# Letting the copy and the product of the first half of turned attention heads wait for their own half only

**Trace summary.** One profiled execution on the slowest core, in us unless ns is written; L12 is line 12 of the kernel. 1 busy time (PEld: TensorE's weight loads), 2 busy tenths in 40 slices (PEclk: granted clock), 3 DMA queues, 4 the chain that ended last, 5 costly groups with the idle time before them and its releaser, 6 DMA issues. The chain is left out here.

```text
span 9662.9 us, 77894 instructions
## 1 busy us (share of the span) xinstructions
PE 5829.8 (60%) x19923; PEld 3107.2 (32%) x19923; DVE 5121.2 (53%) x14388; ACT 3420.5 (35%) x6461; POOL 6468.8 (67%) x6274
## 2 busy tenths in 40 slices
PE   6566565665669865664646100898868976600487
PEld 6533232333335422332223000343324544400254
DVE  4234444444446565565656588444458865510676
ACT  0045353444423343443434011343435643300244
POOL 6667777777777577777777777774750027777466
PEclk7578787887779977887868555999989988855799
DMA  5854332232369733332322222222325532222343
GB/s 141 121 153 118 100 101 91 96 98 90 100 171 261 212 94 95 93 104 87 100 89 92 73 80 74 71 70 54 77 57 168 167 107 74 70 50 52 101 154 117
DMA packets 1079024, 1020.09 MB, mean 106 GB/s; under 512 B 646271, under 2 KB 701965, under 8 KB 1066033
## 3 DMA queue, kind: packets, MB, share of 16 engines
q1 hardware_dynamic: 805822, 882.52, 28.9%
q0 software_dynamic: 200480, 130.29, 7.7%
q10 hardware_dynamic: 72275, 2.32, 0.9%
HBM read 492.60 MB, written 599.31 MB: 113 GB/s over the span
## 5 line engine op out<-in xcount | busy, mean ns | idle before, releaser
L756 POOL DMA_INDIRECT gathered<-u,place_of_source x1564 | 1651.8, 1056 | 513.5 <-issue 475.5
L756 POOL DMA_INDIRECT gathered<-hop,place_of_source x1564 | 1612.7, 1031 | 506.1 <-issue 475.8
L791 DVE TENSOR_TENSOR weighted<-gathered,bank 128x512 f32<-128x512 f32 (+1 forms) x490 | 335.4, 684 | 1596.2 <-DMA gathered<-hop,place_of_source 776.7
L805 DVE SCALAR_TENSOR_TENSOR sums<-sums,same_as_before,weighted 128x64 f32<-128x64 f32 x3510 | 984.0, 280 | 98.4 <-DVE weighted L791 39.7
L756 POOL DMA_INDIRECT gathered<-x,row_of_source x782 | 808.0, 1033 | 299.3 <-issue 233.8
L818 DVE SCALAR_TENSOR_TENSOR first_node_sum<-sums,ends_first,first_node_sum 128x64 f32<-128x64 f32 x2786 | 774.1, 278 | 6.4 <-DVE sums L805 4.9
L519 PE MATMUL bank<-dense_a,center 128*128 128x512 f32 x588 | 427.1, 817 | 411.6 <-DVE dense_a L543 278.5
L519 PE MATMUL bank<-dense_tmp,mean 128*128 128x512 f32 x980 | 549.2, 679 | 42.5 <-ACT dense_tmp L528 41.1
L2546 POOL DMA_INDIRECT out_dram<-lane_out,node_to_write x392 | 386.6, 986 | 273.0 <-ACT lane_out L2465 166.8
L756 POOL DMA_INDIRECT pair<-h_sage,row_of_source x391 | 405.2, 1036 | 219.3 <-issue 118.9
L756 POOL DMA_INDIRECT gathered<-y,place_of_source x391 | 404.5, 1035 | 190.6 <-issue 118.9
(11 more groups left out here) (518 smaller groups left out, 14563.7 us busy)
## 6 DMA issues: line engine op xcount, KB each, us to landing
head_sums<-head_sums SPq DMA_DIRECT2D x98, 1024.0 KB, 4.7
y<-conv_out SPq DMA_DIRECT2D x294, 256.0 KB
conv_out<-y SPq DMA_DIRECT2D x245, 256.0 KB, 3.3
hop<-sums SPq DMA_DIRECT2D x196, 256.0 KB
turned<-rows_turned SPq DMA_DIRECT2D x196, 256.0 KB, 2.6
cat<-turned SPq DMA_DIRECT2D x196, 256.0 KB
u<-conv_out SPq DMA_DIRECT2D x196, 256.0 KB
lane_raw<-x SPq DMA_DIRECT2D x196, 256.0 KB, 3.4
```

The costliest lines, as they stand in the source:

```text
L756: return e.indirect_dma_start(out=into, out_offset=None, in_=tab, in_offset=bass.IndirectOffsetOnAxis(ap=index, axis=0), bounds_check=top, ...
L791: e.tensor_tensor(weighted[g % 2][:, 0:n, :], st.rows_of(g), over(st.weight[:, cols], D), ALU.mult).then_inc(st.weighed.handle, 1)
L805: e.scalar_tensor_tensor(s[:, k, :], b, go[:, t:t + 1], m[:, k, :], ALU.mult, ALU.add).then_inc(st.summed.handle, 1)
```

**Timings so far.**

- median of 3 runs: 9679.07 us
- the profiled execution's own time: 9664.59 us
- its span in the trace: 9662.9 us
- busy: PE / DVE / ACT / POOL: 5829.8 / 5121.2 / 3420.5 / 6468.8 us
- first attention stage: about 7255 to 7905 us of the span
- second attention stage: about 9052 to 9662.9 us, the end of the program

**Reference program.**

```python
coef = ex / (denom[dst] + 1e-16)          # one share per edge and head
msg = x[src] * coef[:, :, None]           # source features, weighed by head
agg = segment_sum(msg, dst)               # sum over the edges of a node
gat_out = agg.reshape(N, H * C) + bias
x = layernorm(x + gat_out @ dense_w + dense_b)
```

**Patch.** Two semaphores per lane are added. One (`half_turned`) counts when the first 8 transposes of a half are done, and the copy of the first bank waits for it; the copy of the second bank waits for `chain` as both did. The other (`half_moved`) counts when the first copy is done, and the first product waits for it; the second product waits for `chain`. The names under which the semaphores are made are those of semaphores of earlier stages, which are used again with their counts going on. No instruction is added, dropped or put in another place on any engine; the waits and counts on existing instructions change.

```diff
+        half_turned = [sem(name, 2 * n) for name, n in zip(("conv_turned", "conv_mult", "rows_turned"), per_lane)]
+        half_moved = [sem(name, 2 * n) for name, n in zip(("conv_moved", "conv_hidden", "rows_moved"), per_lane)]
...
+            for l, W in enumerate(lanes):
+                W.place = l
...
                             m = e.matmul(to, s[:, at_], ident[:], start=False, stop=True, is_transpose=True)
+                        if c == 0:
+                            m.then_inc(half_turned[W.place].handle, 1)
                     m.then_inc(W.chain[0].handle, 1)
                     yield W.n(j, 4 + 3 * q)
-                    e.wait_ge(*W.at(j, 0, 4 + 3 * q))
                     for c in range(2):
+                        e.wait_ge(*(W.at(j, 0, 4 + 3 * q) if c else half_moved[W.place](2 * j + q + 1)))
                         m = e.matmul(W.bank[0][1][:, :], stack_w[:, c, q, :], W.b(f"gt{c}", 0), start=q + c == 0, stop=q + c == 2 and v2)
...
-                    e.wait_ge(*W.at(j, 0, 3 + 3 * q))
                     for c, b in enumerate((W.bank[0][0], more[g % len(more)])):
+                        e.wait_ge(*(W.at(j, 0, 3 + 3 * q) if c else half_turned[W.place](2 * j + q + 1)))
                         m = e.copy(W.b(f"gt{c}", 0), b[:, :])
+                        if c == 0:
+                            m.then_inc(half_moved[W.place].handle, 1)
                     m.then_inc(W.chain[0].handle, 1)
```

More of the change, by code:

```diff
@@ L2362, in attend @@
                                                sem("attend_fixed", 1))
+        per_lane = in_slots(LANES, lambda g: 1)
+        half_turned = [sem(name, 2 * n) for name, n in zip(("conv_turned", "conv_mult", "rows_turned"), per_lane)]
+        half_moved = [sem(name, 2 * n) for name, n in zip(("conv_moved", "conv_hidden", "rows_moved"), per_lane)]
         put = [sem(f"attend_put{l}", 16 * K8 * n) for l, n in enumerate(in_slots(LANES, lambda g: 1))] if not v2 else None
```

**Estimate beforehand.** No engine was taken as the bound, but a ring of waits between PE and ACT; 55 us (second stage) + 60 (first) - 2 = 113 off 9664.59 gives 9552, as a median 9566 us, range 9550 to 9602.

**Effect.** Faster: a run takes 1.1% less time than it did.

| | before | after |
|---|---|---|
| median | 9680.54 us (4 runs, 9672.64 to 9682.28) | 9573.02 us (4 runs, 9570.66 to 9574.67) |
| ratio | | 0.9886, 95% interval 0.9875 to 0.9898 |
| span of the profiled execution | 9662.9 us | 9573.0 us |
| first stage: first to last start of the weighing (L2574, now L2583) | 596.3 us | 530.2 us |
| second stage: first to last start of an indirect write (L2546, now L2555) | 560.4 us | 519.5 us |

The change makes the kernel 1.1% faster; the forecast was 9566 us, the measured median is 7 higher. Lines after the change are up to 9 higher: the transposes are L2417 and L2418, the copies L2436, the products L2425, the third product L2427, the sums L2597, the own share L2604, the copy to `lane_out` L2474.

A forecast was written before the change was run, and what follows sets the result against it.

The forecast's parts named there:

- The ring and its two shortcuts: Attention stages: PE transposes, ACT copies, PE products wait in turn; earlier copy and product save 0.89 us per second-stage half.
- First stage, 60 us less 2: First attention stage: group falls from 12.63 to DVE's 11.33 us, 1.30 less for 46 groups, minus 2 us.
- the handshakes: New waits and counts: 0 us in the second stage, 0.05 us per group, 2 us, in the first.
- Second stage, 55 us: Second attention stage: POOL's indirect writes become the bound at 1.29 us each, 560.4 falling to 505.7 us.
- the prediction's own signs of being wrong: First copy still after the 16th transpose, transposes over 0.109 us apart on average, or unheld POOL writes slower than 1.29.
- The tail: Second stage's ends: first write 1 to 2 us sooner, a late tail can eat as much; gather leaves POOL 24 writes' slack.
- The sum: Both stages: 55 + 60 - 2 = 113 us less, giving a median of 9566 us, 1.2% faster.
- Other rhythm: Rival, chance 0.11: lanes lock in another rhythm, first stage stops at 11.9 us per group, gaining 34; 9590 to 9600 us.
- Queueing only: Rival, chance 0.07: only the second copy's queueing is saved, products start 0.48 us earlier, not 0.89; 9591 us.
- No change: Rival, chance 0.04: the 8th transpose's count is seen only with the 16th, so the first copy starts as before; 9679 us.
- Slower: Rival, chance 0.03: counts mid-run drain PE and the split wait breaks pipelining, 0.16 us per joint; 9743 or about 9710.

The follow-up runs named there:

- seven writes: Changed kernel with 7 of the 8 indirect writes per group in the second stage, the eighth's rows left unwritten: 9517.2 us.
- narrow sums: Changed kernel with the second stage's sums along the edges done over 64 of 256 columns only: 9567.55 us.

**Why the prediction was right, point by point.**

- **The ring and its two shortcuts.** Right. The products were to start 0.44 us after the L444, and do; the copies were to stand 0.87 apart, and stand 0.86. The half of each wait (0.48) was right as well, by the two kernels that have one of them. PE's ring of the second stage was put at 9.72 and is 9.52 (seven writes): once the products have no idle time in front of them the four records take 1.88 us and not 1.98, 0.1 per half, which the sum left out.
- **First stage, 60 us less 2.** It came to 66.1 between first and last weighing (596.3 to 530.2), 1.38 per group and not 1.30, over 48 groups and not 46. The limit named, DVE without its wait, is right: DVE's idle time at L571 is 0.0. Its pace is 11.25 and not 11.33, since the window's mean wait of 1.35 was the better figure than the 1.29 of the one group. The 2 us for the handshakes don't show.
- **Second stage, 55 us.** The mechanism was right (POOL becomes the limit, ACT then waits for its writes), the size was not: 42.9. The step that failed is "POOL's row of 392 writes [...] will take 392 x 1.29 = 505.7": it took 519.5. Writes slower than 1.29 with nothing to hold them were one of the prediction's own signs of being wrong. The 1.29 was read from a stage in which POOL's writes and DVE's operations stood in a fixed rhythm that seldom let them meet (9 slow in 393). With the idle time gone POOL runs through DVE's operations and meets two to four of them per group. The forecast also let ACT and PE run ahead of POOL by some two groups, "that costs nothing more". They did run ahead, and it was in that part that POOL had three or four slow writes per group (10.8 us), against two afterwards (10.5). With one wait alone nothing runs ahead for long (10.53 us per group throughout), and the 392 intervals took 515.6 and 515.8. The Trainium skill (SBUF — State Buffer, section "SBUF: two separate sides") states that a DVE operation with two SBUF inputs and a GpSimd operation that reads SBUF share a pair of ports, which the first to start holds for its whole instruction. It doesn't say there that an indirect DMA is such an operation. The traces agree in part: what reads PSUM (L2583, L2604) delays nothing, and L573 makes a write up to 0.29 us longer in the changed kernel and up to 0.52 with narrow sums. They differ in the 43 places where a sum started 0.08 us before the write: the sum, first to start, doesn't hold the write up, and is itself only 0.055 us longer, not held for the write's 0.98. That the ports are the reason is the Trainium skill's account; the runs show which operations collide and by how much. It was open to the prediction, which looked for what speaks against the change among PE's counts only.
- **The tail.** Right: the gather of the first sums held nothing up. POOL's first write came 2.0 us sooner after the stage's start (36.5 against 38.5 us), forecast 1 to 2.
- **The sum.** 113 us was forecast for the stages and 113.2 measured, by two errors that cancel: 12 too much in the second stage, 8 too little between first and last weighing of the first, and 4 more in its tail. That the sum hit is luck, not accuracy: each of the two stages was off by 12 us. The median fell by 6 us less than the stages, within the interval of the ratio. The profiled execution of before had been a quick one ahead of the stages, which the forecast's 14 us between it and the median allowed for.
- **The rivals.** Other rhythm: no in the first stage, where L571 comes every 11.15 to 11.26 us and the rival had 11.9; in the second the rhythm does change on the way, from 9.52 to 10.5, as POOL's pace takes over. Queueing only: is what one wait does. No change: the count of the 8th transpose is seen at once. Slower: eight counts per run cost nothing.

**What to carry to other kernels.**

- Where two engines hand a pair of tiles to and fro in an order that keeps both waiting, give each tile its own semaphore: the gain per turn is what can be read off as the distance between the released instruction's start and the end of what stands before it in its engine's order, and it goes on until the next engine's own time.
- Before counting on that next engine's pace, look at what it will run beside. A duration read from a rhythm in which two engines seldom met is the best case, not the mean.

**What the runs showed of the hardware that had not been expected.**

- An indirect DMA on POOL takes 0.98 us, and up to 1.50 where it starts 0.10 us or more after the start of a sum on two SBUF operands, or beside L573: the rest of that DVE operation less 0.12 us is added (102 of 102 slow writes within 0.02 us). Where the sum started only 0.08 us before, the sum is 0.055 us longer and the write isn't (43 times). Taking 192 of 256 and 448 of 512 columns out of those operations brought the writes back to 1.29 us apart.
- Counts on transposes in a run are free: with 8 in 16 they stay 0.11 us apart, and the copy behind them starts when it did.
- The same work ahead of the first changed stage took 7258 to 7284 us in thirteen traces. A profiled execution can be 20 us off another by that alone, so a stage's span tells more than the program's.
